# Attention that sums normalised rows before it projects them, with its terms made on VectorE

### What is the reference?

```python
h = relu(layernorm(x)); x = x + L0(h, adj)   # 7 layers of masked sigmoid attention
h = relu(layernorm(x)); x = x + L1(h, adj)   # below
h = relu(layernorm(x)); x = x + L2(h, adj)   # graph convolutions on the first 25 nodes
h = relu(layernorm(x)); x = x + L3(h, adj)   # adj @ h @ W_rel + h @ W_root

def L1(x, adj, W, a):
    h = x @ W
    e = leaky_relu((h @ a[:d])[:, :, None] + (h @ a[d:])[:, None, :], 0.2)
    attention = softmax(where(adj > 0, e, -9e15), axis=2)
    return attention @ h
```

### What was edited?

For L1 the normalised rows stay rows (`H`, with ReLU on VectorE). VectorE multiplies them by `W a` (on all partitions) and sums along the row, for the target and the source term. The target term is spread to all rows by transposes of a broadcast column. The sums over the probabilities are formed on `H`, come out transposed, are copied by ScalarE (`attT`) and then multiplied by `W` (`apply`, a half later). `attention_add` takes its result from there. In the first turn z comes behind the sums and the transposes of the sums behind the first logits; the second batch's input transpose goes behind the first half's logits; the second `x` and the first adjacency swap queues. Some fillers change halves, and the list behind the last pair is in another order, with its last two batches' norms in tiles of their own.

```diff
+                def spread_targets(m, bank):
+
+                    to = fill(("dst", m), bank)
+                    pe.wait_ge(target_ready, m + 1)
                     for c in range(C):
-                        ins = tp(to[:, chunk(c)], xn[LN_ATT][:, c, :], ident[0:P, 0:P])
-                    fills_bank(ins, ("hT", m))
...
+                        ins = tp(to[0:P, chunk(c)],
+                                 terms[m % LANES][:, 1, c:c + 1].to_broadcast([P, P]),
+                                 ident[0:P, 0:P])
                     fills_bank(ins, ("dst", m))
-
-                def project(m, bank):
...
-                def project_last(m, bank):
...
                 def attend(m, c, bank):
                     to = fill(("att", m, c), bank)
                     when_emptied(pe, ("PT", m, c))
-                    when_emptied(pe, ("haug", m))
-                    when_emptied(pe, ("haug_last", m))
+                    pe.wait_ge(H_ready, m + 1)
                     for jc in range(C):
-                        ins = mm(to[0:P, 0:D], probs_tile(m, c)[:, chunk(jc)],
-                                 haug[m % LANES][:, jc, 0:D], start=(jc == 0), stop=(jc == C - 1))
+                        ins = mm(to[:, 0:P], H[m % LANES][:, jc, :],
+                                 probs_tile(m, c)[:, chunk(jc)], start=(jc == 0), stop=(jc == C - 1))
                     fills_bank(ins, ("att", m, c))
+
+                def apply(m, c, bank):
+
+                    to = fill(("app", m, c), bank)
+                    when_emptied(pe, ("att", m, c))
+                    fills_bank(mm(to[0:P, 0:D], attT[m % LANES][:], w_l1[:], start=True, stop=True),
+                               ("app", m, c))
...
-                    q_and_z(n)
+                    q_product(n)
+                    if p >= 1 or n == 0:
+                        z_product(n)
...
+                    if p >= 1 and k in (6, 8, 10, 12):
+                        apply(now, (k - 6) // 2, "TR")
+                        apply(now + 1, (k - 6) // 2, "ATT")
                     if n:
                         y_sum(n - 1)
+                    if p == 0 and n:
+                        z_product(n)
...
+                    if n == 0:
+                        input_transpose(1, "TR")
                     if p >= 1 and k in (2, 3):
-                        project_dst(now + k - 2, "ATT")
-                        project(now + k - 2, "TR")
+                        spread_targets(now + k - 2, "ATT")
...
-                load_x(1)
+                load_adjT(0)
...
-                act.dma_start(adjT[0][0][0:P], adjT_rows[0]).then_inc(adjT_loaded[0], 16)
+                act.dma_start(X[:, 1], x_rows[1]).then_inc(x_loaded[1], 16)
...
+                def attended_out(m, c):
+                    key = ("att", m, c)
+                    when_filled(act, key)
...
+                    empties(fn(attT[m % LANES][:], bank_of(key)[:, 0:P], ACT.Copy), key)
...
+                def att_rows(m):
+
+                    a = m % LANES
+                    dve.wait_ge(rstd_ready[LN_ATT], m + 1)
...
+                    for c in range(C):
+                        ins = ts(H[a][:, c, :], X[:, m, c, :], mv[LN_ATT][a][:, c, 0:1],
+                                 rstd[LN_ATT][a][:, c:c + 1], ALU.subtract, ALU.mult)
+                    ins.then_inc(xn_ready[LN_ATT], 1)
+                    dve.wait_ge(xn_ready[LN_ATT], m + 1)
+                    ts(H[a][:], H[a][:], 0.0, None, ALU.max).then_inc(H_ready, 1)
+
+                def attention_terms(m, i):
...
+                    tt(xn[LN_IN][:], H[a][:], wa_rows[:, i:i + 1, :].to_broadcast([P, C, D]),
+                       ALU.mult).then_inc(products_ready, 1)
+                    dve.wait_ge(products_ready, 2 * m + 2 - i)
+                    nc.vector.reduce_sum(terms[a][:, i, :], xn[LN_IN][:], AX_X)\
+                        .then_inc((source_ready, target_ready)[i], 1)
...
                     if p >= 1 and k == 1:
-                        ln_rows(LN_ATT, now)
...
+                        att_rows(now)
+                    if p >= 1 and k in (2, 3):
+                        attention_terms(now + k - 2, 1)
+                    if p >= 1 and k in (6, 8, 10, 12):
+                        for a in range(LANES):
+                            attention_add(now + a, (k - 6) // 2)
```

More of the change, by code:

```diff
@@ L103, in build @@
         shift = [[sb(f"shift{s}_{i}", [P, C]) for i in range(2)] for s in range(4)]
-        xn = [sb(f"xn{s}", [P, C, D]) for s in range(2)]
-        HE = [sb(f"HE{a}", [D, N]) for a in range(LANES)]
-        haug = [sb(f"haug{a}", [P, C, D + 1]) for a in range(LANES)]
+        xn = [sb("xn", [P, C, D])]
+        E = [sb(f"E{a}", [P, N]) for a in range(LANES)]
+        H = [sb(f"H{a}", [P, C, D]) for a in range(LANES)]
+        terms = [sb(f"terms{a}", [P, 2, C]) for a in range(LANES)]
+        attT = [sb(f"attT{a}", [D, P]) for a in range(LANES)]
         dst = [sb(f"dst{a}", [P, N]) for a in range(LANES)]
@@ L373, in q_and_z, with z_product @@
                         .then_inc(q_done, 1)
+                def z_product(n):
+                    l = layer_of(n)
                     if n:
@@ L599, in half @@
                     step = (k - 5) // 2 if k in (5, 7, 9, 11) else None
-                    q_and_z(n)
+                    q_product(n)
+                    if p >= 1 or n == 0:
+                        z_product(n)
                     if p >= 1 and k < LANES:
                         final_linear(now + k, "ATT")
+                    if p >= 1 and k in (6, 8, 10, 12):
+                        apply(now, (k - 6) // 2, "TR")
+                        apply(now + 1, (k - 6) // 2, "ATT")
                     if n:
                         y_sum(n - 1)
+                    if p == 0 and n:
+                        z_product(n)
                     if p >= 3 and k == 0:
                         hidden_rel(r, "ATT")
-                    if k == 0:
+                    if p >= 1 and k == 0:
                         input_transpose(LANES * p + 1, "TR")
[L611 to L621, removed]
+                    if p >= 3 and k in (1, 2, 3):
+                        conv(r, (k - 1,), "TR")
                     if p >= 1 and step is not None:
@@ L642, in half @@
                         norm_transposes(3, "ATT")
-                    if n:
+                    if p >= 1:
                         pe.wait_ge(qT_ready, n + 1)
                         y_transpose(n - 1, 0)
-                    logits(n, 0)
-                    if n:
+                        logits(n, 0)
                         y_transpose(n - 1, 1)
+                    else:
+                        logits(n, 0)
+                        if n:
+                            y_transpose(n - 1, 0)
+                            y_transpose(n - 1, 1)
                     logits(n, 1)
@@ L685, in half @@
                         to = fill(("wa",), "ATT")
-                        fills_bank(mm(to[:, 0:D + 1], w_l1T[:], a_rep[:], start=True, stop=True),
-                                   ("wa",))
+                        for i in range(2):
+                            ins = mm(to[0:P, chunk(i, D)], a_rep[:, i, 0:P], w_l1T[:], start=True,
+                                     stop=True)
+                        fills_bank(ins, ("wa",))
                 pe.wait_ge(start_loaded, start_value)
@@ L737, in _ @@
                     group_hidden(LAST, next(fast), part, groups)
+                apply(m1, 3, next(fast))
+                hidden_rel(B - 4, "M", 0)
+                hidden_transpose(B - 3, "Z", 0)
+                group_support(LAST, 0, next(fast))
+                hidden_rel(B - 3, "M", 0)
+                group_support(LAST, 1, next(fast))
                 hidden_transpose(B - 4, "TR", 1)
                 hidden_transpose(B - 3, "Z", 1)
+                group_out(LAST, next(fast))
                 hidden_rel(B - 4, "M", 1)
@@ L970, in half @@
                         add_final_bias(following + 1)
-                    if p == LAST and k == 12:
+                    if p == LAST and k == 13:
                         for m in (B - 4, B - 3):
@@ L991, in _ @@
                     add_hidden(m, 0)
-                for m in (B - 4, B - 3):
-                    inverse_std(LN_OUT, m, 1)
-                inverse_std(LN_HID, B - 4, 0)
+                inverse_std(LN_OUT, B - 4, 1)
                 inverse_std(LN_ATT, m1)
+                inverse_std(LN_OUT, B - 3, 1)
                 for m in (B - 4, B - 3):
@@ L1070, in leaky @@
                     if c == 0:
-                        when_emptied(act, ("haug", m))
-                        when_filled(act, ("haug_last", m))
+                        act.wait_ge(source_ready, m + 1)
                         when_emptied(act, ("dst", m))
-                    elif m // LANES < LAST:
+                    if c and m // LANES < LAST:
                         when_filled(act, ("PT", m, c - 1))
-                    if c == C - 1:
```

(204 more changed lines are left out.)

144 lines of the change are left out of this document (55 added, 89 removed).

### What does the profiler show before the change?

One profiled execution on the slowest core, in us unless ns is written; L12 is line 12 of the kernel. 1 busy time (PEld: TensorE's weight loads), 2 busy tenths in 40 slices (PEclk: granted clock), 3 DMA queues, 4 the chain that ended last, 5 costly groups with the idle time before them and its releaser, 6 DMA issues.

```text
span 1467.7 us, 23493 instructions
## 1 busy us (share of the span) xinstructions
PE 1430.4 (97%) x8764; PEld 1061.3 (72%) x8764; DVE 911.7 (62%) x2790; ACT 827.7 (56%) x1438; POOL 177.1 (12%) x229
## 2 busy tenths in 40 slices
PE   5999999999999999999999999999999999999987
PEld 3666767776777777777777777777777777777777
DVE  3566656657665666666666566665666666555673
ACT  2444447554667456664467645766457564667552
POOL 2002100101111010111011111110111110010122
PEclk9999999999999999999999999999999999999999
DMA  5300100022001210112001120002201011011011
GB/s 165 121 2 1 49 22 2 1 70 82 1 29 43 71 47 1 36 62 75 22 2 35 63 97 0 24 13 73 86 1 36 19 64 63 1 36 44 20 62 29
DMA packets 44749, 61.34 MB, mean 42 GB/s; under 512 B 2112, under 2 KB 43998, under 8 KB 44638
## 3 DMA queue, kind: packets, MB, share of 16 engines
q1 hardware_dynamic: 43845, 58.78, 11.6%
q10 hardware_dynamic: 793, 1.07, 0.2%
HBM read 55.54 MB, written 4.10 MB: 41 GB/s over the span
## 4 chain that ended last, share of the span: by engine, by line
PE 95%; DVE 3%; issue 1%; DMA 0%; ACT 0%; POOL 0%; POOLq 0%; DVEq 0%; ACTq 0%
PE Y L398 27%; PE L L388 25%; PE M L415 7%; PE Z L377 7%; PE M L372 7%; PE M L407 3%; PE L L475 3%; PE L L566 3%; PE L L466 2%; PE L L517 1%; PE L L508 1%; PE L L430 1%; PE L L444 1%; PE L L550 1%; PE L L562 1%
## 5 line engine op out<-in xcount | busy, mean ns | idle before, releaser
L388 PE MATMUL L<-qT,xT 128*125 128x500 f32 x896 | 434.3, 585 | 0.0
L398 PE MATMUL Y<-zaug,S 125*125 125x129 f32 x3584 | 415.4, 273 | 0.0
L398 PEld LDWEIGHTS Y<-zaug,S 125*125 125x125 f32 x3584 | 405.7, 187 | 0.0
L1356 DVE TENSOR_TENSOR S<-S,adjT 125x500 f32<-125x500 f32 x448 | 303.3, 695 | 157.1 <-ACT S L1036 150.3
L1036 ACT ACTIVATE S<-L 125x500 f32<-125x500 f32 x448 | 253.2, 586 | 49.9 <-PE L L388 49.7
L1363 DVE SCALAR_TENSOR_TENSOR ysum<-zaug,Y 125x258 f32<-125x258 f32 x224 | 94.9, 424 | 260.6 <-PE Y L398 260.6
L388 PEld LDWEIGHTS L<-qT,xT 128*125 128x125 f32 x896 | 150.4, 188 | 103.3 <-issue 87.5
L1043 ACT ACTIVATE tT<-M,b 128x500 f32<-128x500 f32 x112 | 75.8, 677 | 197.0 <-PE M L407 197.0
L377 PEld LDWEIGHTS Z<-w0T,xT 128*125 128x125 f32 x896 | 116.2, 189 | 52.3 <-issue 52.3
L889 POOL TENSOR_TENSOR rstd<-var_eps,neg_half 125x4 f32<-125x4 f32 (+2 forms) x72 | 76.1, 1057 | 643.4 <-DVE var_eps L1302 391.4
L1026 ACT ACTIVATE qT<-M,bq 128x500 f32<-128x500 f32 x112 | 75.7, 676 | 96.1 <-PE M L372 96.1
(11 more groups left out here) (236 smaller groups left out, 1443.7 us busy)
## 6 DMA issues: line engine op xcount, KB each, us to landing
adjT<-in_adjT SPq DMA_DIRECT2D x17, 976.6 KB
adjN<-in_adj SPq DMA_DIRECT2D x16, 976.6 KB
adj<-in_adjT SPq DMA_DIRECT2D x14, 976.6 KB
X<-in_x SPq DMA_DIRECT2D x16, 250.0 KB
out_x<-X SPq DMA_DIRECT2D x14, 250.0 KB
adjT<-in_adjT ACTq DMA_DIRECT2D x1, 976.6 KB
w1g<-in_w1g SPq DMA_DIRECT2D x1, 640.0 KB
w2g<-in_w2g SPq DMA_DIRECT2D x1, 640.0 KB
```

The source lines that it names most:

```text
L388: mm(LOGIT[c], x_of(n)[:, chunk(c)], qT[:], start=True, stop=True)\
L398: ins = mm(y_out(ic), S[:, jc, chunk(ic)], zaug[a][:, jc, :], start=(jc == 0), stop=(jc == C - 1))
L1356: tt(S[:, c, :], S[:, c, :], adjT[m % LANES][m // LANES % 2][0:P, c, :], ALU.mult).then_inc(S_ready, 1)
```

### How fast was the old version?

| | before |
|---|---|
| median of three runs | 1468.15 us (1468.04 to 1469.37) |
| profiled execution | 1469.57 us, span 1467.7 us |
| TensorE busy | 1430.4 us (97%) |
| VectorE busy | 911.7 us (62%) |
| ScalarE busy | 827.7 us (56%) |
| GpSimd busy | 177.1 us (12%) |
| TensorE busy, 0 to 50 us | 33.06 us |
| TensorE busy, 1320 to 1467.7 us | 130.78 us |
| TensorE's waits for the normalised sums `yn` | 3.3 us in 13 waits |

### What did the forecast say?

The prediction took TensorE's own work to bound the seven turns; 11.8 + 4.5 + 1.5 + 1 = 18.8 us off 1468.15 gave 1449.4 us, range 1442 to 1457.

### What happened to the run time?

The kernel now needs 0.84% less time.

| | before | after |
|---|---|---|
| median, in one set of runs | 1468.43 us | 1456.17 us (1455.18 to 1457.32) |
| ratio | | 0.9916, 95% interval 0.9899 to 0.9933 |
| profiled execution | 1469.57 us, span 1467.7 us | 1457.32 us, span 1455.5 us |
| TensorE busy | 1430.4 us | 1421.9 us |
| VectorE busy | 911.7 us | 949.1 us |

What follows compares the result with a forecast made beforehand.

Steps and rivals of the forecast that it cites:

- the start: Kernel start: logits could start about 15 us, when Z is done, instead of 21.14; counted as 4.5 us gained.
- the other order of the first turn: First turn: the new order removes part of 3.3 us of waits for normalised rows; counted as 1.5 us gained.
- TensorE's lighter attention: Attention in seven turns: 2.14 us dropped and 1.30 added per batch, leaving 0.84; 11.8 us gained for 14 batches.
- the new list behind the last pair: Behind the last pair: TensorE loses 1.7 us of work, VectorE gains about 5; 1 us gained, very unsurely.
- the time follows TensorE's own work: In seven turns TensorE, busy 195.00 of 195.00 us, sets the time if new VectorE work doesn't hold it up.
- The forecast that this work fits: Per batch, VectorE's some 3 us more fits halves of about 14 us with 4 us idle; no stall expected.
- The slower end: Whole kernel: VectorE delays, a longer end chain and a late adjacency together give about 1472 us; slower had chance 0.05.
- VectorE holding TensorE up by 2 us a turn: Halves 1 to 3: VectorE's added work delays masks and row norms; TensorE waits about 2 us in each of 7 turns.
- a late adjacency: Kernel start: the adjacency, now behind the start loads, lands late; no size of its own given.
- a longer end: Behind the last pair: the end chain grows by 6 us.

### Why was the prediction right in sign and two thirds in size?

The kernel took 1456.17 us, where 1449.4 was forecast with a range of 1442 to 1457; before it took 1468.43. The sum had four terms: 4.5 us from the start, 1.5 from the other order of the first turn, 11.8 from TensorE's lighter attention, 1 from the new list behind the last pair. In the profiled executions these gave 6.2, 3.6, 5.7 and -3.2 us. That the time lies inside the range is partly luck: the first two terms gave 3.7 us more than counted, and without these it would have been 1459.9 us. Below, a turn is the work on one pair of batches, in 14 halves, one per layer and batch; both are counted from 0.

**Main cause of the measured gain: the first turn.** The second turn starts 9.7 us earlier, at 158.7 instead of 168.4 us. With the first turn's orders alone, and the old attention and list, it started 9.4 us earlier, and the kernel took 1457.69 us, ratio 0.9926 to the kernel before. The whole change has 0.9916. The lighter attention and the new list together are worth only the rest, about 1.5 us, which is inside the intervals of the two ratios.

**The start: right in mechanism, too small in size.** The forecast let the logits start when z is done and left the second batch's transpose and query product behind them, for 4.5 us. The logits ran at 14.87 instead of 21.14 us, and the second half started 6.2 us earlier. The 1.7 us more are mostly the logits themselves: 4.26 us instead of 5.46. Before, TensorE had sat idle for 5.29 us ahead of them, and its granted clock was at half (1.2 GHz) from 18.2 to 25.0 us; afterwards it follows z at once and the clock is at full from 16.2 us on. The second x, now issued ahead of the large first adjacency, arrived 3.8 us earlier, and the adjacency came at 16.49 us, in time for the sums at 21.23. Between 5 and 16 us the loads ran at 125 GB/s in both kernels at a share of 0.36 to 0.37 of the 16 DMA engines, and at 243 GB/s with share 1.00 from 17 to 21 us. The Trainium skill, page "DMA: Bandwidth & Descriptors", section "Why a DMA increments its semaphore by 16 and not by 1", says that a copy is spread over the largest number of engines up to 16 that divides the slowest dimension of both its sides; for 125 rows that is 5 engines, an estimated share of 0.31, a little under the 0.36 measured.

**The order in the first turn: named rightly, too small.** I took part of the 3.3 us that the profile booked as TensorE's waits for the normalised sums. Halves 1 to 13 got 3.6 us shorter. (Half 1 takes over part of half 0's gain or loss: with the same new start, half 0 took 8.4 to 9.5 us in six executions, the first two together 19.9 to 20.0. So the 9.7 us of the turn are firmer than their split.) The booked wait was itself too small: from start to start, less the pace of the columns, TensorE lost 4.4 us in this place in turn 0 before and nothing after. The next point says why the booking misses it.

**The attention: the step that failed.** It was the first one: TensorE was busy for 195.00 of 195.00 us, so that "the time follows TensorE's own work". Dropping four transposes, a 500-column product and four projections and adding four transposes and four products is 0.84 us per batch, 1.68 per turn, and those prices held. (The 195 us are more than the whole turn I took them for: a turn takes 171 to 176 us there and a half about 12.5, not 14. The sum goes by batches and doesn't change.) But turns 3 to 6 got shorter by 1.08 us each, turns 1 and 2 by 0.15: with turn 7, 5.7 us instead of 11.8. In place of TensorE's own work, waits for VectorE's normalised rows set part of the time. The busy share can't show a wait of this kind: a MATMUL of 500 columns is recorded 0.58 us long, while the next starts 0.42 us after it, so TensorE can stand still for 0.16 us and count as busy. A wait of 0.35 us in half 4 appears as 0.18. The Trainium skill, page "Perfetto Trace Analysis", section "Tensor Engine Instruction (MATMUL, LD_WEIGHTS)", says that the profiler estimates the end of a matmul and doesn't observe it; here the record runs on 0.16 us past the next start.

What TensorE waits for: it sums a half's rows, then transposes the normalised ones. VectorE needs about 1.1 us to scale and normalise the second half of them, and one pair of logits covers 0.84. Earlier, parts of the projections, a transpose or a convolution row stood between the sums and the transposes and covered the rest. The change took away or moved just that work, in half 4 of turns 3 to 7 and in halves 2 to 4 of turns 1 and 2. With one row of the convolution put back there, half 4 of turns 3 to 6 got 0.4 us shorter, the turns 0.3; with z put there in turn 1, that turn got 1.3 us shorter and so stood 1.5 us under the kernel before, of the 1.68 forecast; the whole kernel took 1453.59 us instead of 1456.17. In turn 2 the same edit gained nothing, since ScalarE's list then evicted z before a norm of 1.64 us, the transposes' eviction came late, and TensorE waited 1.1 us for it.

It was hardly VectorE's new work, 3.2 us per batch (2.3 net of the evictions it lost, by its busy time): with the terms made from 8 of 128 columns turns 3 to 6 stayed at 175.0 us, and turns 1 and 2 got 0.4 us shorter each. The forecast that this work fits held in turns 3 to 6 and missed 0.4 us in each of turns 1 and 2. What is left of the shortfall in turns 3 to 6, about 0.2 us each, lies in halves 5, 7, 9 and 11, where the sums over the probabilities run; I haven't isolated it.

**The list behind the last pair: wrong in sign.** Instead of 1 us gained, 3.2 us were lost in the profiled pair (96.9 against 93.7 us), though TensorE had less work. At the full clock throughout, the old list took 90.5 us (in the kernel with the first turn's orders alone) and the new one 93.2 (with 28 idle products added in its waits; that kernel took 1453.59 us), so 2.7 us belong to the new list. Of these, the terms cost about 1.0 us: made from 8 of 128 columns they brought TensorE that much earlier to the last products of the group stage (L2). The rest is read from the traces, and no run isolates it: the new list reaches the last product of that stage only 0.9 us sooner, though two rows of a convolution and the products around them, which stood ahead of it, now follow; from there on TensorE needs 24.2 us against 20.5. The clock makes up the remaining 0.5 us: the half clock, 13.6 us of it against 6.8, cost the new list 3.7 us and the old one 3.3. This part changes from one execution to the next, so I put no fixed price on it.

**The slower end** that the forecast named, VectorE holding TensorE up by 2 us a turn and a late adjacency, did not come (VectorE's terms cost 0.4 us in two turns); only its third part, a longer end, did, with 3.2 us instead of 6.

### What carries over to other kernels?

Before you price work that leaves a full engine, look at what stands behind it in that engine's list: if it covers another engine's latency, its time comes back as a wait, and it pays to put something else in its place. On TensorE read this from starts, not from busy time: start to start minus the pace of the columns is the wait. Look for order first in a turn that is short of such filler: here the first turn gave 9.7 us of the 12.3 by its order alone.

### What was not expected of the hardware?

The same list of instructions ran behind the last pair with 6.8 us at the half clock in one execution and none in another, 93.7 and 90.5 us, with the same waits of up to 2 us in it; and with 28 products whose results nobody reads in such waits the new list was 3.7 us shorter (96.9 to 93.2 us). A matmul group of 1.11 us took 2.04 us in the low stretch. In seven other executions of the kernel before, the one with the highest granted clock (0.999 on average) took 1466.19 us, the two with the lowest (0.994) 1468.12 and 1469.78. So two kernels that differ by 3 us in a stretch with waits can differ by their clock alone; compare the granted clock of the stretch first.

An fp32 product of 128 columns costs two MATMULs 0.109 us apart, and a transpose of 125 columns one of 0.106 to 0.109 us. So four transposes of a broadcast column cost half of the product of 500 columns that they stand in for: 0.43 against 0.84 us.
